# An attention block and a routed expert block on one core: weight preparation, normalising and products moved between engines

### Which function is being tuned?

```
x, ctx: (8, 256, 512) float32
# cross attention, for each of 8 batch items b
h      = layernorm(x[b])
theta  = theta_w @ ctx[b];  phi = phi_w @ h;  g = g_w @ h       # 128 x 512 each
p      = softmax(theta.T @ phi)                                  # 512 x 512
t      = (p @ g.T).T                                             # 128 x 512
t      = relu((t - mean(t)) * rsqrt(var(t) + eps) * gamma + beta)
x[b]  += tanh(g_xattn) * (out_w @ t + ctx[b])
# 8 experts, all of them for every token, mixed by "golden" weights
y      = layernorm(x)
w      = golden_weights(y @ Wr)                                  # 8 weights per token
x     += tanh(g_ffn) * sum_e w[e] * ((silu(y @ Wg[e]) * (y @ Wu[e])) @ Wd[e])
```

### What was edited?

- The first expert's pieces: the maximum moves from turns 0, 3, 6 to turns 1, 4, 7 (in the place where p was normalised); `w_in_place` of these three pieces moves from ScalarE to VectorE, behind `weights_scale` in the same turn; `w_high_blocks` and `w_sums` go to turns 2 and 5, `w_high_sums` and `w_low_blocks` to 3 and 6, `w_low_sums` to 4 and 7. The load of a raw piece now stands behind the load of in2.
- ScalarE normalises p (four copies with a scale behind the eviction of g), VectorE no longer does.
- GpSimd's three products per unit go to VectorE in all units; GpSimd keeps the low halves. In the main loop VectorE does the product 12 of a unit at the start of the next.
- In the drain x's sums for items 5, 6, 7 go to VectorE, and all engines' orders are rewritten: the third weight piece, the router's first exponentials and `route_distances(0)` come early, `attend(8)` before `router(8)`, `attention_out(9)` before `transpose_x(9)`, `weights_maximum(3)` near the end; `attention_added` is split from `statistics_2`. A third exponential writes the tile that `route_top` uses up, instead of a VectorE copy. TensorE's wait for all logits moves from the main loop's start to `spread_maximum(3)`.

The diff, cut to its core:

```diff
@@ SyncE
             load_x(4)
+            load_in2(4)
             load_raw(1)
-            load_in2(4)
...
@@ GpSimd
-            def hidden22(q):
-                pool.wait_ge(silu22, q + 1)
-                pool.wait_ge(u22_ready, q + 1)
-                nc.gpsimd.tensor_tensor(tu[TY], tg[TY], tu[TY], ALU.mult).then_inc(h22_ready, 1)
+            def low22(q):
                 h_low(q, 1, 1, 1, tu[TY])
...
                 if i == 2:
+                    w_sums(0)
+                if i == 3:
                     w_low_blocks(0)
+                if i == 4:
                     w_low_sums(0)
...
             def drain():
                 inverse_deviation_h(6)
                 x_sums(4)
                 x_low(4)
+                w_low_down(2)
+                inverse_deviation_h(7)
+                x_low(5)
                 inverse_deviation_2(6)
...
@@ ScalarE, turn
                     nc.scalar.copy(gx.rearrange("p a l -> p (a l)"), ps_gx[:]).then_inc(gx_ready, 1)
+                    act.wait_ge(rinv_ready, i + 1)
+                    for j in range(TT):
+                        nc.scalar.activation(prob[:, j], prob[:, j], ACT.Copy, scale=rinv[:, j:j + 1]) \
+                            .then_inc(prob_ready, 1)
+                if i == 2:
+                    w_high_blocks(0)
+                if i == 5:
+                    w_high_blocks(1)
...
-                if i == 1:
-                    w_in_place(0)
-                    w_high_blocks(0)
...
@@ ScalarE, drain
                 tx_of(8)
+                w_high_down(2)
+                route_inhibition(0)
                 x_copied(5)
                 x_high(5)
+                route_weights(0)
+                x_high_sums(5)
                 gate11(0)
...
@@ VectorE
+            def w_in_place(n):
+                dve.wait_ge(w_scaled, n + 1)
+                nc.vector.tensor_scalar(raw[:], raw[:], scale[:, n:n + 1], None, ALU.mult).then_inc(raw_scaled, 1)
...
+            def hidden22(q):
+                dve.wait_ge(silu22, q + 1)
+                dve.wait_ge(u22_ready, q + 1)
+                nc.vector.tensor_tensor(tu[TY], tg[TY], tu[TY], ALU.mult).then_inc(h22_ready, 1)
...
-                    dve.wait_ge(rinv_ready, i + 1)
-                    for j in range(TT):
-                        nc.vector.tensor_scalar(prob[:, j], prob[:, j], rinv[:, j:j + 1], None, ALU.mult) \
-                            .then_inc(prob_ready, 1)
+                if i in (1, 4, 7):
+                    weights_maximum((i - 1) // 3)
...
+                if i in (1, 4, 7):
+                    weights_scale((i - 1) // 3)
+                    w_in_place((i - 1) // 3)
...
@@ VectorE, drain as it reads after the change
                 z_second(8)
                 statistics_h(8)
                 read_logits(3)
                 route_z_of(0)
                 sum_u2(0)
                 route_distances(0)
                 mean_and_spread_h(8)
                 attention_added(8)
                 x_sums(5)
                 variance_h(9)
                 z_first(9)
                 z_second(9)
                 hidden11(0)
                 statistics_2(8)
                 sum_w(0)
                 shift_2(9)
                 attention_added(9)
...
                 sum_12(1)
                 hidden21(1)
                 route_mix(0)
                 coefficients(0, (0,))
                 hidden12(1)
                 weights_maximum(3)
                 route_z_of(1)
                 route_distances(1)
@@ VectorE, main loop
+                if q > 2:
+                    hidden12(q - 1)
                 sum_u2(q)
...
                 sum_21(q)
+                hidden22(q)
                 n = weights_loaded_in(q)
                 if n is not None:
                     weights_maximum(n)
                 sum_12(q)
+                hidden21(q)
@@ TensorE
             def spread_maximum(n):
...
+                if q == 2:
+                    pe.wait_ge(logits_ready, NB)
...
             pe.wait_ge(xt_ready, NB * 2)
-            pe.wait_ge(logits_ready, NB)
```

More of the change, by code:

```diff
@@ L577, in drain @@
                 x_low(4)
+                w_low_down(2)
+                inverse_deviation_h(7)
+                x_low(5)
                 inverse_deviation_2(6)
-                inverse_deviation_h(7)
-                x_sums(5)
-                hidden11(0)
+                low11(0)
                 inverse_deviation_2(7)
-                x_low(5)
-                x_sums(6)
-                hidden22(0)
                 x_low(6)
[L587 to L590, removed]
+                low22(0)
+                low21(0)
                 x_low(7)
[L592 to L595, removed]
+                low12(0)
+                low11(1)
+                low22(1)
+                low21(1)
+                low12(1)
             turns(turn)
@@ L606, in _ @@
                     w_low_down(n)
[L607 to L610, removed]
+                low11(q)
+                low22(q)
+                low21(q)
+                low12(q)
         @block.scalar
@@ L1065, in attention_added, with statistics_2 @@
                         .then_inc(acc_added, 1)
+            def statistics_2(i):
                 for j in range(CT):
@@ L1145, in drain @@
                 z_second(8)
+                statistics_h(8)
                 read_logits(3)
-                statistics_h(8)
+                route_z_of(0)
                 sum_u2(0)
+                route_distances(0)
                 mean_and_spread_h(8)
                 attention_added(8)
+                x_sums(5)
                 variance_h(9)
                 z_first(9)
+                z_second(9)
+                hidden11(0)
+                statistics_2(8)
+                sum_w(0)
                 shift_2(9)
-                hidden11(0)
-                z_second(9)
-                sum_w(0)
+                attention_added(9)
+                statistics_2(9)
+                x_sums(6)
+                shift_2(10)
                 read_logits(4)
-                attention_added(9)
-                shift_2(10)
                 sum_22(0)
-                route_z_of(0)
                 sum_21(0)
+                hidden22(0)
+                route_zone(0)
+                hidden21(0)
+                sum_12(0)
+                x_sums(7)
                 read_logits(5)
-                sum_12(0)
+                hidden12(0)
+                route_top(M1)
                 sum_u2(1)
-                route_distances(0)
                 hidden11(1)
@@ L1169, in drain @@
                 read_logits(6)
-                route_zone(0)
+                route_top(M2)
                 sum_22(1)
-                route_top(M1)
+                read_logits(7)
                 sum_21(1)
-                route_top(M2)
+                hidden22(1)
+                route_fallback()
                 sum_12(1)
-                read_logits(7)
-                weights_maximum(3)
-                route_fallback()
+                hidden21(1)
                 route_mix(0)
                 coefficients(0, (0,))
+                hidden12(1)
+                weights_maximum(3)
                 route_z_of(1)
+                route_distances(1)
             dve.wait_ge(projT_mm, 1)
@@ L1288, in _ @@
                     coefficients(0, (1,))
+            hidden12(UNITS - 1)
             for t in range(8):
@@ L1560, in drain @@
                 products5(1)
+                router(12)
                 products4(1)
-                router(12)
                 products3(1)
```

119 lines of the change are left out of this document (57 added, 62 removed).

### Where does the old version spend its time?

One profiled execution on the slowest core, in us unless ns is written; L12 is line 12 of the kernel. 1 busy time (PEld: TensorE's weight loads), 2 busy tenths in 40 slices (PEclk: granted clock), 3 DMA queues, 4 the chain that ended last, 5 costly groups with the idle time before them and its releaser, 6 DMA issues.

```text
span 1142.8 us, 13502 instructions
## 1 busy us (share of the span) xinstructions
PE 1081.5 (95%) x5018; PEld 510.8 (45%) x5018; DVE 613.4 (54%) x1055; ACT 424.1 (37%) x595; POOL 605.9 (53%) x472
## 2 busy tenths in 40 slices
PE   6898898669999999999999999999999999999998
PEld 3454454324444444444444444444444444444443
DVE  5797995387764444444444444444444444443332
ACT  3546554535332443244324432443244324432220
POOL 3557865756642774277427742774277427742221
PEclk9999999889999999999999999999999999999999
DMA  6121200011110111011101110111011101100111
GB/s 203 38 74 38 92 1 1 1 38 38 37 38 0 38 38 37 1 38 38 37 1 38 38 37 1 38 38 38 1 37 37 38 1 37 37 1 1 37 37 74
DMA packets 22065, 39.68 MB, mean 35 GB/s; under 512 B 2672, under 2 KB 3312, under 8 KB 22000
## 3 DMA queue, kind: packets, MB, share of 16 engines
q1 hardware_dynamic: 20864, 38.29, 10.1%
q10 hardware_dynamic: 1136, 0.53, 0.2%
HBM read 34.62 MB, written 4.19 MB: 34 GB/s over the span
## 4 chain that ended last, share of the span: by engine, by line
PE 80%; DVE 12%; POOL 3%; issue 2%; ACT 2%; DMA 1%; SPq 0%; DVEq 0%; POOLq 0%; ACTq 0%
PE bank L1312 15%; PE bank L1315 15%; PE bank L1314 15%; PE bank L1382 9%; PE bank L1380 9%; PE bank L1381 9%; DVE slot_h L1112 2%; PE bank L1428 1%; PE bank L1475 1%; PE bank L1439 1%; DVE tiles L967 1%; ACT raw L649 1%; DVE nmax L943 1%; PE bank L1417 1%; DMA out_bc<-in_L_xattn_out_b_dram 1%
## 5 line engine op out<-in xcount | busy, mean ns | idle before, releaser
L1312 PE MATMUL bank<-xh,wset 128*128 128x512 f16 x896 | 342.4, 382 | 20.2 <-ACT tiles L673 6.9
L1314 PE MATMUL bank<-xl,wset 128*128 128x512 f16 x896 | 342.1, 382 | 0.0
L1315 PE MATMUL bank<-xh,wset 128*128 128x512 f16 x896 | 342.0, 382 | 0.0
L504 POOL TENSOR_TENSOR slot_l<-tiles,slot_h 128x512 f16<-128x512 f32 x128 | 148.2, 1158 | 268.5 <-ACT slot_h L686 259.9
L686 ACT CAST slot_h<-tiles 128x512 f16<-128x512 f32 x128 | 79.1, 618 | 372.4 <-PE bank L1382 192.6
L1253 DVE SCALAR_TENSOR_TENSOR acc<-bank,coef,acc 128x512 f32<-128x512 f32 x128 | 95.7, 750 | 195.6 <-PE bank L1382 195.5
L1380 PE MATMUL bank<-wset,slot_h 128*128 128x512 f16 x512 | 194.7, 380 | 2.2 <-POOL slot_l L504 2.2
L1382 PE MATMUL bank<-wset,slot_l 128*128 128x512 f16 x512 | 194.9, 381 | 0.0
L1381 PE MATMUL bank<-wset,slot_h 128*128 128x512 f16 x512 | 194.8, 380 | 0.0
L972 DVE TENSOR_TENSOR tiles<-bank,tiles 128x512 f32<-128x512 f32 x160 | 110.4, 690 | 152.3 <-ACT tiles L673 100.5
L975 DVE SCALAR_TENSOR_TENSOR tiles<-bank,h_scale,tiles 128x512 f32<-128x512 f32 x160 | 119.8, 749 | 62.2 <-PE bank L1315 61.8
(11 more groups left out here) (162 smaller groups left out, 1192.2 us busy)
## 6 DMA issues: line engine op xcount, KB each, us to landing
raw<-in_L_ffn_Wg_dram SPq DMA_DIRECT2D x8, 1024.0 KB, 5.2
raw<-in_L_ffn_Wu_dram SPq DMA_DIRECT2D x8, 1024.0 KB, 5.2
raw<-in_L_ffn_Wd_dram SPq DMA_DIRECT2D x8, 1024.0 KB, 5.1
acc<-in_x_dram SPq DMA_DIRECT2D x8, 512.0 KB, 4.6
out_dram<-acc SPq DMA_DIRECT2D x16, 256.0 KB, 2.0
tiles<-in_ctx_dram SPq DMA_DIRECT2D x7, 512.0 KB, 3.7
tiles<-in_ctx_dram ACTq DMA_DIRECT2D x1, 512.0 KB, 4.0
wset<-in_L_xattn_ln_gamma_dram SPq DMA_DIRECT2D x1, 256.0 KB, 3.9
```

The lines of the kernel that those rows point to most:

```text
L504: nc.gpsimd.tensor_tensor(slot_l[:, o], of, slot_h[:, o], ALU.subtract).then_inc(hl_ready, 1)
L1312: nc.tensor.matmul(ps[:], a, xh[:, form_x, k, tok], start=(fresh and k == 0), stop=False, skip_group_check=True)
L1314: nc.tensor.matmul(ps[:], a, xl[:, form_x, k, tok], start=False, stop=False, skip_group_check=True)
L1315: last = nc.tensor.matmul(ps[:], b, xh[:, form_x, k, tok], start=False, stop=(k == 1), skip_group_check=True)
```

### How long did it take before?

| what | us |
|---|---|
| median of 3 runs (lowest to highest) | 1144.96 (1144.52 to 1146.51) |
| the profiled execution | 1144.77 |
| its span, first to last instruction | 1142.8 |
| TensorE busy in the span | 1081.5 (95%) |
| VectorE, ScalarE, GpSimd busy | 613.4, 424.1, 605.9 |

### What happened to the run time?

The kernel now needs 1.5% less time.

The changed kernel takes **1128.91 us** (median; 1127.85 to 1130.28), the kernel before 1145.74 beside it: a ratio of 0.9849, 95% interval 0.9834 to 0.9864. The profiled execution has a span of 1125.9 us (1142.8 before) and a granted clock of 0.988 (0.984). The forecast was 1126 with a range of 1107 to 1138.

The account below looks back on a forecast made before the run. TensorE was taken to bound the main loop, leaving only the waits before it to win. On 1144.77 us, -9.1 + 1.3 - 6.2 - 1.9 - 4.3 + 1.2 = -19.0 gave 1126 us, range 1107 to 1138.

Parts of the forecast that it names:

- Turn 2: Turn 2: weights no longer ahead of thetaT on ScalarE, statistics_h no longer behind normalising; 16.6 us, minus 9.1.
- Turn 5: Turn 5: GpSimd's w_low_sums(0) holds first_normalised, copy late; waits 2.2 and 4.9, low clock 1.6; 26.4 us, plus 1.3.
- the pieces are shorter or end before vh is wanted: Turns 6 and 7: GpSimd's weight pieces would not delay vh; 18.4 us each, minus 6.2 and minus 1.9.
- Drain: Drain before the main loop: old waits of 25.0 us removed, new ones of 20.7 added; minus 4.3.
- VectorE arrives late: Drain, spread of the fourth weight: its maximum comes late on VectorE; at least 3.8 us of wait, taken as 5.
- Main loop: Main loop: products moved to VectorE take 0.65 to 0.74 us and stay covered; nothing counted.
- I leave the loss at low clock as it is: Drain: as many long waits as before, so no change counted for TensorE's time lost at low clock.
- Tail: Last unit: VectorE does hidden21 behind sum_12, without cover; last wait 3.3 instead of 2.15 us, plus 1.2.
- C: Rival, main loop: products held behind GpSimd's low parts, 15 units lose 1.8 us each; 1153 us, chance 0.07.
- A: Rival, turns 4 and 7: GpSimd's long pieces and VectorE slip past each other, turn 5 takes 17.7; 1112 us, chance 0.22.
- D: Rival, turns: weight pieces move but each turn finds another equal wait, only turn 2 gains; 1137 us, chance 0.08.
- B: Rival, drain: no shorter, low clock behind four long waits and VectorE later at the spread; 1136 us, chance 0.18.

Follow-up runs that it names:

- e4: Changed kernel with normalising of p back on VectorE, ahead of the weight maximum, and none on ScalarE: 1143.73 us.
- e5: Kernel before with only the normalising of p moved from VectorE to ScalarE, behind gx: 1138.30 us.
- e10: Changed kernel with the first expert's w_low_sums left out but for 16 columns of one form, part of the computation missing: 1121.15 us.
- e11: Changed kernel with the x sums of blocks 5 to 7 back on GpSimd, each ahead of its x_low: 1133.65 us.
- e3: Changed kernel with the three products of units 2 to 31 back on GpSimd, the drain keeping them on VectorE: 1125.62 us.
- e7: Changed kernel with VectorE's end of drain reordered: sum_12, hidden21, fourth weight's maximum and hidden12 before fallback and mix; second group's distances and weights in unit 2: 1122.44 us.
- e2: Changed kernel with weights_maximum(3) alone moved on VectorE from nearly the drain's end to directly behind hidden22(1): 1127.58 us.
- e9: Changed kernel with the edits of e3 and e7, and the first expert's low sums split into four GpSimd instructions: 1115.39 us.
- e8: Changed kernel with e3, e7, first expert's low sums in four, route_distances(0) behind attention_added(8), attention_added(9) ahead of sum_w(0), weights_scale and w_in_place behind next turn's row maxima: 1116.91 us.
- e12: Changed kernel with the edits of e9 and the x sums of e11 on GpSimd together: 1120.21 us.

### Why was the prediction right, and where it was not?

Forecast -19.0, measured -16.9 on the spans (1125.9 less 1142.8). Stage by stage, with the prediction's terms:

| stage | forecast | measured |
|---|---|---|
| start and turn 1 | not counted | -0.9 |
| turn 2 | -9.1 | -9.6 |
| turns 3 and 4 | 0 | +1.1, -0.9 |
| turn 5 | +1.3 | -0.4 |
| turn 6 | -6.2 | -4.1 |
| turn 7 | -1.9 | -0.3 |
| drain | -4.3 | -5.2 |
| main loop and tail | 0 and +1.2 | +2.1 and +1.2 |

- **Turn 2** went as told: no wait, 16.18 (forecast 16.6; the eight transposes of x take 1.04 and not the 0.6 that this takes off turn 3's 17.22). e4 (20.75) and e5 (23.38) show that it takes both of the reasons given, pieces off ScalarE and normalising off VectorE.
- **Turn 5**: the second first_normalised held by w_low_sums, a wait for it of 1.91 (forecast 2.2), one for the copy of 3.20 (4.9), 1.6 at low clock (1.6). Mis-sized: the copy, which ended 12.1 us into the turn and not near 14. w_in_place, at 1.43 us on VectorE and not 1.7 to 2.0, is 0.3 to 0.6 of that (the four-instruction price of normalising does not carry over to one instruction of 2048 elements); first_normalised, done 3.7 into the turn and not some 4, is 0.3; the rest lies in steps between that the forecast did not price singly.
- **Turns 6 and 7** are where a step failed: "the pieces are shorter or end before vh is wanted". In turn 6 w_low_blocks(1) (2.32 us, to 133.65) held first_normalised to 133.9, and in turns 6 and 7 the copies are waited for (1.54 and 1.98). I had costed VectorE's list between vh and the copy in turn 5 alone; attention_added and statistics_2 stand ahead of the copies in the other turns too (0.99 of wait in turn 3). e10 has these waits as well (2.13 and 1.97 in turns 6 and 7), so w_low_sums is not their cause. The trace of turn 7 shows holds in that list (first_normalised 3.48 us, then 0.67 and 1.29 for the two instructions ahead of the copy, where 0.99, 0.15 and 0.74 are seen elsewhere in these traces); whether the copies would be late without them, for VectorE's list alone, no run tells apart, and the cause stays open. 20.5 and 20.0 instead of 18.4 each are 3.7 us.
- **Drain**: the waits sum to 20.7, as forecast, partly by luck: vh 2.62 (1.9), copy 2.37 (3.9), attention_added 3.91 and 2.21 (3.7 and 3.2), spread 6.25 (5), small ones 3.4 (3.0). At the spread "VectorE arrives late" by some 1.6 us (1.2 was taken): the second half of sum_12 begins at 227.03, where the product that it adds was there at some 225.4, because route_fallback's seven steps stand ahead of sum_12, not for its load (e11); and the mix and coefficients took 2.9 instead of some 2. The remaining 0.9 are clock: 61.41 us busy instead of 62.20.
- **Main loop**: products wait for nothing there, as told; VectorE's product took 0.68, the value taken, but hidden12, which meets GpSimd's low21, 1.12 in most units, hidden by TensorE's other work. The missing 2.1 is clock: the 12 matmuls behind the spread came every 0.43 us instead of 0.22, 2.6 in all, while other waits fell by 0.3. With the drain's 0.8 less, "I leave the loss at low clock as it is" missed by 1.8.
- **Tail**: 3.42 instead of 2.15, forecast 3.3.

Of the rivals, C did not come: no down product waits in the main loop behind unit 4. A came in part in e10 (turn 5 at 19.27, the wait for vh gone), when GpSimd's piece was taken away, not by itself. The section Optimizing Scalar/DVE Operations of the Trainium skill (Perfetto Trace Analysis) warns that moving work between VectorE and GpSimd may not help. Measured here: for the products that holds (e3: they cost 1.3 to 2.9 us), for the x sums it does not (e11: they bring 5.5). D, only turn 2 gains, falls by turn 6 and the drain. B, a drain no shorter, falls by 5.2 us.

### What carries over to other kernels?

Where one part of a change brings work to an engine and another takes work off it, price them as a pair, turn by turn: here one alone gave 7 us, the other 1, both 17. Before an instruction is put ahead of others on an engine, list what TensorE wants from that engine until the end of the list, in every turn and not only in the one where the long piece stands. A wait that has the same length to the hundredth in many variants is a chain with a fixed start, not a backlog: it is shortened by taking work out of the chain, as e7 did, not by relieving the engine elsewhere. After it is shorter, look for the next thing that TensorE wants from that engine: in e2 a wait of 6.25 us went and one of 4.36 appeared 30 us later.

### What was not expected of the hardware?

- The lock between VectorE and GpSimd works in both directions. While VectorE's w_in_place ran (95.77 to 97.20 in the changed kernel), one of GpSimd's x subtractions of 128x256 took 1.70 us, where its neighbours take 0.72:

```profile
95.77 1.43 DVE L920 TENSOR_SCALAR raw<-raw,scale 128x2048 f32<-128x2048 f32 x1
...
95.39 0.72 POOL L444 TENSOR_TENSOR wset<-wset 128x256 f32<-128x256 f32 x1
96.07 1.70 POOL L445 TENSOR_TENSOR wset<-wset 128x256 f32<-128x256 f32 x1
```

  The page SBUF — State Buffer (section SBUF: two separate sides) of the Trainium skill says that whoever starts first keeps the shared ports for the whole instruction. The trace agrees: the 1.70 is near 0.72 and the 1.13 that was left of VectorE's instruction (to 97.20), 1.85 in sum.
- Splitting the 4 us piece in four did not quarter the harm: the pair of first_normalised went from 6.14 to 3.23 us (e9), against 2.38 without the piece, and in e9 the next two VectorE instructions of 128x1, 0.16 and 0.22 us alone, took 0.93 and 1.08 beside the remaining pieces of 1.2.
- TensorE's clock makes a wait cost more than its length: 3.20 us were followed by 1.6 lost at half clock (1.2 of 2.4 GHz), 6.25 by 2.6, 3.42 by 1.6. It is not certain for a given wait: behind 2.2 us the last unit lost 1.7 in the kernel before and nothing in e3, e5, e8, e9 and e12, and behind 3.42 nothing in e11.
